# Outputs of the first four token tiles in two halves, with their norms a unit later, in a fused attention and mixture-of-experts kernel

## The edit

`outputs(0)` is issued in two halves of two tiles, the first in step 3 between the transposes of unit 4 and attend 3, the second in step 4 between the scores of unit 7 and the transposes of unit 5; it was one block in step 2. The statistics, `attended`, the statistics of the experts' input and `experts_input` of group 0 each stand one step later on VectorE, and so do the powers on GpSimd. `input_transposed(0)` stands behind the last unit on all three engines, and `logits(0)` behind the projection.

```diff
--- before.py
+++ after.py
@@ -381,8 +381,8 @@
                             pool.sem_inc(pool_past, 1)
                         pool.tensor_copy(ctxV[:, p - 2, :, :],
                                          ctxT[:, p - 2, :, bass.ds((b + 1) * M, M)]).then_inc(ctxV_ok, 1)
-                    if last and p in (3, 5):
-                        tail_power(0, (p - 3) // 2)
+                    if last and p in (4, 6):
+                        tail_power(0, (p - 4) // 2)
                     if last:
                         split_lo(*{1: (0,), 2: (1, 2), 3: (), 4: (3,), 5: (4,), 6: (5, 6, 7), 7: ()}[p])
                 if not last:
@@ -554,8 +554,6 @@
                         else:
                             values(b + 1, p - 5, Rb[:, :])
                         next_probabilities(p)
-                    if last and p == 7:
-                        input_transposed(0, S[:, 0, 1, :])
                     if not last:
                         qk_part(b + 1, p - 1, Rb[:, :])
                     if not with_values:
@@ -564,6 +562,7 @@
                         split_hi(*{1: (0, 1), 2: (2,), 3: (3,), 4: (4, 5), 5: (6, 7), 6: (8,)}[p])
                 o_part(b, UNITS - 1)
                 if last:
+                    input_transposed(0, S[:, 0, 1, :])
                     start_sum(0, S[:, 0, 1, :])
                     split_hi(9)
                     act.activation(spare[:], mhalf[:, 0:1], ACT.Gelu)
@@ -770,18 +769,20 @@
                     last = pe.transpose(bank[0:HEADS, t % CT * P:(t % CT + 1) * P], pn[:, t, :], ident[:, :])
                 last.then_inc(pnT_mm, 1)
 
-            def outputs(g):
+            def outputs(g, tiles=None):
 
                 pe.wait_ge(pnT_sb, g + 1)
                 if g:
                     pe.wait_ge(x1_ok, g)
-                for t in GROUPS[g]:
+                tiles = tiles or GROUPS[g]
+                for t in tiles:
                     if t % QT == 0:
                         pe.wait_ge(y_sb, t // QT + 1)
                     dst = Rb[:, t % CT * DIM:(t % CT + 1) * DIM]
                     pe.matmul(dst, yT[:, t * P:(t + 1) * P], ident[:, :], start=True, stop=False)
                     last = pe.matmul(dst, pnT[:, t % CT * P:(t % CT + 1) * P], NW[:, :], start=False, stop=True)
-                last.then_inc(y_mm, 1)
+                if tiles[-1] == GROUPS[g][-1]:
+                    last.then_inc(y_mm, 1)
 
             def input_transposed(c, bank):
 
@@ -818,12 +819,12 @@
 
                 for p in range(1, UNITS):
                     with_values = p in (1, 2) or p in (5, 6) and not last
-                    if last and p == 7:
-                        input_transposed(0, S[:, 0, 1, :])
                     if p + 3 < UNITS:
                         scores(b, p + 3, None)
                     elif not last:
                         scores(b + 1, p + 3 - UNITS, None)
+                    if last and p == 4:
+                        outputs(0, range(QT, CT))
                     if with_values:
 
                         if last and p == 2:
@@ -845,10 +846,10 @@
                         qk(b + 1, p - 1, Rb)
                     elif p == 1:
                         null_transposed(0, Rb)
-                    elif p == 2:
-                        outputs(0)
                     if not with_values:
                         next_transposes(p)
+                    if last and p == 3:
+                        outputs(0, range(0, QT))
                     attend(b, p)
                     if last and p in (5, 7):
                         null_transposed((p - 3) // 2, S[:, 0, 0, :])
@@ -859,8 +860,10 @@
                     transposes(b + 1, 1, None)
                     pe.wait_ge(qk_lo, UNITS * (b + 2) - 1)
                 if last:
+                    input_transposed(0, S[:, 0, 1, :])
+                project(b, S[:, 1, 0, :] if last else Rb)
+                if last:
                     logits(0)
-                project(b, S[:, 1, 0, :] if last else Rb)
                 if not last:
                     attend(b + 1, 0)
                     pe.wait_ge(y_sb, b + 1)
@@ -1206,18 +1209,18 @@
 
                         if p == 1:
                             null_transposed(0, Rb)
-                        elif p == 3:
+                        elif p == 4:
                             output_statistics(0)
-                        elif p == 4:
+                        elif p == 5:
                             attended(0)
-                        elif p == 5:
-                            input_statistics(0)
                             null_transposed(1, S[:, 0, 0, :])
                         elif p == 6:
+                            input_statistics(0)
+                        elif p == 7:
                             experts_input(0)
-                        elif p == 7:
-                            input_transposed(0, S[:, 0, 1, :])
                 o_part(b, UNITS - 1)
+                if last:
+                    input_transposed(0, S[:, 0, 1, :])
                 if not last:
                     maxima((b + 1, 3), (b + 1, 2))
                     probabilities(b + 1, 1)
```

## The computation

```python
# x (4, 256, 128), ctx_2048 (4, 256, 256); 16 heads of 64
q = _split_heads(jnp.einsum('bnd,df->bnf', x, Wq))      # x is normalized here
...
k = jnp.concatenate((nk, k), axis=-2)                   # one null key and value per head
v = jnp.concatenate((nv, v), axis=-2)
q = q * scale
sim = jnp.einsum('bhid,bhjd->bhij', q, k)
attn = jax.nn.softmax(sim, axis=-1)
out = jnp.einsum('bhij,bhjd->bhid', attn, v)
out = out.transpose(0, 2, 1, 3).reshape(b, -1, INNER)
out = jnp.einsum('bnf,fd->bnd', out, Wout)              # then norm, and x + out
...
logits = flat @ router_w.T + router_b                   # flat is x, normalized again
topk_vals, topk_idx = jax.lax.top_k(logits, TOP_K)
topk_w = jax.nn.softmax(topk_vals, axis=-1)
for e in range(n_exp):
    cw = jnp.sum(jnp.where(topk_idx == e, topk_w, 0.0), axis=-1)
    y = jax.nn.gelu(flat @ w1[e].T + b1[e], approximate=False)
    y = y @ w2[e].T + b2[e]
    out = out + y * cw[:, None]
```

## Where the time went without the edit

| | |
|---|---|
| median of three runs | 303.85 us (303.38 to 305.39) |
| profiled execution, its own time | 303.29 us |
| span of the profile | 301.4 us |
| granted TensorE clock, mean | 0.995 |
| PE busy | 282.2 us (94%) |
| DVE busy | 229.4 us (76%) |
| ACT busy | 217.3 us (72%) |
| POOL busy | 118.3 us (39%) |

### Its profile

The page is one execution under the profiler, slowest core; times in us unless marked ns, Lnnn a source line. Parts: engine busy times, 40 slices in busy tenths (PEclk is TensorE's granted clock), DMA queues, the critical chain, the costliest instruction groups (busy, mean ns, idle before and its releaser), DMA issues.

```text
span 301.4 us, 5992 instructions
## 1 busy us (share of the span) xinstructions
PE 282.2 (94%) x1958; PEld 228.4 (76%) x1958; DVE 229.4 (76%) x580; ACT 217.3 (72%) x574; POOL 118.3 (39%) x215
## 2 busy tenths in 40 slices
PE   5897999999999999999999995899999999999991
PEld 5886878787777878777778763588788887887880
DVE  2898697867467767468774739788999989399986
ACT  3767667877477776578774959669998877768960
POOL 2796395533235424235242468954311013010001
PEclk9999999999999999999999999999999999999997
DMA  7910600000000000000000020233121110221221
GB/s 214 390 67 1 207 7 2 0 2 0 2 0 0 0 0 0 0 0 0 0 0 0 2 72 0 79 132 128 49 65 43 36 35 0 71 70 39 70 70 35
DMA packets 7763, 14.23 MB, mean 47 GB/s; under 512 B 944, under 2 KB 1968, under 8 KB 7744
## 3 DMA queue, kind: packets, MB, share of 16 engines
q1 hardware_dynamic: 7456, 13.67, 14.0%
q10 hardware_dynamic: 288, 0.32, 0.3%
HBM read 13.43 MB, written 0.56 MB: 46 GB/s over the span
## 4 chain that ended last, share of the span: by engine, by line
PE 75%; DVE 14%; ACT 5%; issue 2%; POOL 1%; DMA 1%; SPq 1%; DVEq 0%; ACTq 0%; POOLq 0%
PE Rb L623 21%; PE S L623 14%; PE Tb L896 11%; PE Ob L676 9%; PE Tb L663 8%; PE S L651 8%; DVE QK L959 2%; PE Tb L623 1%; DVE big L959 1%; ACT Pr L457 1%; DMA V<-in_wq 1%; DVE xn L981 1%; DVE xn L974 1%; ACT V L589 1%; PE Rb L783 1%
## 5 line engine op out<-in xcount | busy, mean ns | idle before, releaser
L314 POOL TENSOR_SCALAR Pr<-Pr,rden 128x256 f32<-128x256 f32 x128 | 58.9, 479 | 89.6 <-DVE rden L1058 89.6
L457 ACT ACTIVATE Pr<-S,nm 128x256 f32<-128x256 f32 x128 | 58.8, 479 | 0.0
L589 ACT ACTIVATE V<-S,cols_sb 128x512 f32<-128x512 f32 x64 | 43.4, 690 | 12.6 <-PE S L623 7.5
L623 PE MATMUL S<-xn2T,big 128*128 128x512 f32 x192 | 46.5, 391 | 0.0
L959 DVE TENSOR_TENSOR QK<-V,QK 128x512 fp32r<-128x512 f32 x64 | 41.7, 698 | 4.4 <-ACT QK L595 4.3
L896 PE MATMUL Tb<-QK,big 128*128 128x512 f32 x180 | 43.7, 392 | 0.0
L623 PEld LDWEIGHTS S<-xn2T,big 128*128 128x128 f32 x192 | 35.8, 188 | 7.3
L1046 DVE TENSOR_REDUCE mx<-S 128x4 f32<-128x1024 f32 x32 | 39.1, 1223 | 2.2 <-PE S L651 0.8
L896 PEld LDWEIGHTS Tb<-QK,big 128*128 128x128 f32 x180 | 33.5, 188 | 7.3 <-issue 0.3
L595 ACT ACTIVATE QK<-V 128x512 fp32r<-128x512 f32 x64 | 38.8, 636 | 0.0
L663 PE MATMUL Tb<-ident,Pr 128*128 128x128 f32 x256 | 33.7, 274 | 3.4 <-POOL Pr L314 3.4
(11 more groups left out here) (166 smaller groups left out, 416.0 us busy)
## 6 DMA issues: line engine op xcount, KB each, us to landing
Wraw<-in_w_t SPq DMA_DIRECT2D x16, 256.0 KB, 2.9
Pr<-cw_scratch SPq DMA_DIRECT2D x16, 256.0 KB, 3.2
Wraw<-in_wv SPq DMA_DIRECT2D x2, 512.0 KB, 8.4
PT<-in_wk SPq DMA_DIRECT2D x1, 768.0 KB, 6.6
acc<-in_wout SPq DMA_DIRECT2D x1, 512.0 KB, 9.6
V<-in_wq SPq DMA_DIRECT2D x1, 384.0 KB, 5.0
x_sb<-in_x SPq DMA_DIRECT2D x1, 384.0 KB, 7.0
yT<-in_ctx_t SPq DMA_DIRECT2D x1, 384.0 KB, 7.9
```

The source lines that it names most:

```text
L314: last = pool.tensor_scalar(Pr[:, p % 2, h, q, :], Pr[:, p % 2, h, q, :], rden[:, p % 4, h * QT + q:h * QT + q + 1], 1.0, ALU.mult, ALU.mult)
L457: last = act.activation(Pr[:, p % 2, h, q, :], S[:, p % 2, h, q * M:(q + 1) * M], ACT.Exp, bias=nm[:, p % 4, i:i + 1], scale=SCALE, accum_ ...
L589: act.activation(Hf[:, f, :], Hb[f], ACT.Gelu, bias=b1_sb[:, place(u)[0] * FC + f:place(u)[0] * FC + f + 1]).then_inc(gelu_done, 1)
L623: last = pe.matmul(dst, a, b_, start=n == 0, stop=n == len(steps) - 1)
```

## On the chip

New time over old: 1.0194, so slower.

| | before | after |
|---|---|---|
| median of four runs | 304.62 us (303.38 to 306.26) | 310.72 us (309.05 to 311.63) |
| profiled execution, its own time | 303.29 us | 311.63 us |
| span of the profile | 301.4 us | 309.7 us |
| granted TensorE clock, mean | 0.995 | 0.973 |
| PE busy | 282.2 us | 288.6 us |

The ratio of the times is 1.0194, with a 95% interval of 1.0160 to 1.0227. So the kernel became 6.1 us slower at the medians.

The account below looks back on a forecast made before the run. ScalarE paces the last batch's units, but a VectorE chain of norms, then transpose, split and logits, ends the stage. Later norms and logits delay the first down product; PE is full after: 303.85 + 3.7 = 307.5 us, range 304.4 to 309.6.

Parts of the forecast that it names:

- The direction: Whole kernel: slower by over 1% was given chance 0.60, within 1% 0.32, faster by over 1% 0.08.
- The outputs no longer stop ScalarE for 3.1 us, but only 0.9 of it stay: Last batch: ScalarE waits about 0.5 and 1.3 us at the halves; exponentials of unit 7 end near 187.1, not 188.0.
- The last step of the norms moves by 3.0 us: Last batch, VectorE: scaling waits behind unit 7's sums, so the experts' input starts near 194.7 us rather than 191.66.
- The projection starts as before, at about 198.2 us: End of last batch, TensorE: projection follows the transposes and starts at about 198.2 us, against 198.01 before.
- The logits behind the projection make TensorE wait 1.7 us for the gates: After the projection: logits end at 202.6 instead of 198.1 us; TensorE waits 1.7 us at the gates' transposes.
- The sum: 3.7 us, and nothing won back: First down product moves from 206.89 to 210.7 us; PE is full from there, so 303.85 + 3.7 = 307.5 us.
- The step that failed: TensorE rows around the last batch's end: the forecast sum contains no term for a fall of the clock.
- The way to the other side: Half blocks hide in PE's waits for POOL, 1.0 and 1.6 us, norms slip little: about 302.5 us; no separate chance given.

## Review

### Why the prediction was wrong in size

The direction was right, and the new order of the work cost what was forecast or a little less. The time was not: 307.5 us were forecast with 309.6 as the upper bound, and the kernel took 310.72. The main cause of the measured 6.1 us is twofold, in about equal shares. TensorE ran at half clock for 13.6 us at the end of the last batch; with 20 products added that nobody reads, to keep it busy, the changed kernel took 307.76 us, so this is 3.0 us. The other 3.1 us are norms and router logits that come too late for the gates. The profiled run of the changed kernel was 1.5 us late before the change began; where starts are compared, this late start is taken off.

- **The outputs no longer stop ScalarE for 3.1 us, but only 0.9 of it stay.** Right. ScalarE waited 0.62 and 1.28 us at the two halves where 0.5 and 1.3 were forecast, and its exponentials of unit 7 ended at 188.4 us, 186.9 with the late start taken off, against 188.1 before, so 1.1 us stayed. The norms of the first four tiles began 3.1 us later than before where 3.3 were forecast: one step later they stand in VectorE's queue behind the sums of unit 7. The Trainium skill, "PSUM — Partial Sum Buffer", section "Engine vs sequencer instructions", says that the queues of ScalarE, VectorE and GpSimd are strictly first in, first out; the trace agrees, since the outputs' statistics ended at 184.9 us and the scaling waited until 189.0 behind the sums of unit 7 (188.5 to 189.1), though VectorE stood idle for 1.5 us just ahead of these sums.
- **The last step of the norms moves by 3.0 us.** Right: it started at 196.15 us, 194.7 with the late start taken off, against 191.66. With the clock held full it moved by 2.6 us.
- **The projection starts as before, at about 198.2 us.** Wrong: 201.19 us, or 199.7 with the late start of that profile taken off, since transposes, outputs and attend ahead of it ran at half clock. With TensorE kept busy it started at 198.67 us, 197.6 on the same scale. It then took 4.43 us, and 3.12 at full clock.
- **The logits behind the projection make TensorE wait 1.7 us for the gates.** Right: 1.68 us. The kernel before with only the tail of the change (transposes of the experts' input behind the last unit, logits behind the projection) took 306.49 us (ratio 1.0054) and has the same wait of 1.68 us, with the norms where they were. So the tail by itself put the first down product 2.5 us later.
- **The sum: 3.7 us, and nothing won back.** The first down product was to start 3.8 us later (the sum then takes 3.7); at full clock it started 3.1 us later, and the time was 1.0095 of before, 2.9 us. The forecast was too high by some 0.7 us there, as the projection, at full clock, started 0.6 us earlier than forecast. At the lower clock that product started 6.5 us later. The forecast also set out from 303.85 us, the median of three runs of the kernel before; with a fourth run it is 304.62. From the first down product on, 94.5 and 94.8 us are the same work, as forecast. The costs of the parts don't add: at full clock halves and later norms alone are 2.6 us at that product, the tail alone 2.5, both 3.1. With the projection ahead of them the logits start when it ends, 27.3 us behind the transposes of unit 3 with the old norms and 27.9 with the later ones, so the later norms cost little more there.
- **The step that failed is a term left out of the sum.** The durations of the kernel before, all taken at full clock, were used for TensorE throughout, and a fall of the clock stood at nothing without a reason, though the new order leaves TensorE less to do ahead of the transposes of unit 7. It waited 2.45 us there, from 188.57 to 191.02, for 0.83 before; the clock fell at 190.5, and rows up to 204.2 us ran at half clock. That term measured 3.0 us by the medians and 3.45 us at the first down product. In the kernel before TensorE idles in units 4 to 6 as well (1.9 of 4 us busy from 184 to 188 us), its longest wait in one piece being 1.6 us, and the clock stayed full. The Trainium skill, "TensorE: Matmul & The Clock Gate", section "What's actually happening", states that the throttled state is the default and that activity releases it; the runs agree, since products that nobody reads kept the clock full in this stretch in all three kernels where they were tried: the changed one, the one without the tail and the one with only the halves. The medians went from 310.72 to 307.76, from 307.86 to 306.26 and from 306.14 to 304.57 us. Only the first of these gains is clear of noise; the first down product started 3.45, 1.3 and 1.4 us earlier.
- **The way to the other side** (half blocks hidden in waits that TensorE had anyway, 302.5 us) did not come true. The halves did hide: alone and at full clock they cost 0.3 us at the medians (ratio 1.0006). But nothing was gained, since the norms, left in the step where they were, started 0.64 us later, not earlier.

How the low clock was brought on was shown only by filling the idle time. The fillings covered several waits at once, so which of them is the one that matters was not separated. The fall doesn't stand at one place of a wait either: it came 2.0 us into the wait of 2.45 us in the changed kernel, 1.1 us behind the end of the same wait in the kernel without the tail, and 0.7 us behind the end of a wait of 2.31 us in the kernel with only the halves.

### What to carry to other kernels

When a change packs TensorE's work more densely in one place and so leaves it idle longer in another, ask of the clock before the sum is made: durations of rows at full clock may not hold behind the new wait, and the price here was as large as that of all reordering. Ask who waits for a result, and not only what it takes to make it: the logits are 1.4 us of TensorE, but from their end to the gates VectorE needed 4.5 us (206.85 to 211.32 in the changed kernel), and TensorE waited for these. Split a change into its parts and measure each at full clock, as a low clock can make a part look dearer than it is (for the halves the first down product moved by 2.0 us, and by 0.6 at full clock).

### What was not expected of the hardware

The clock took long to come back. In the changed kernel it was at half from 190.5 to 204.2 us, although TensorE was busy 12.7 of those 13.6 us and had no gap after 193.4; in the kernel with only the halves it was at half from 188.5 to 195.3 us, and in the one without the tail from 191.6 to 201.9. These three stretches of 13.6, 6.8 and 10.2 us cost 3.45, 1.4 and 1.3 us at the first down product (each against the same kernel with TensorE kept busy), so the cost is not in proportion to their length. A likely reason, not tested by itself, is that part of the slower work lay in waits that were there anyway. Four runs of the changed kernel had mean clocks of 0.972 to 0.981, and the one with the highest was also the fastest, at 309.05 us.

The clock also fell far from the change. In the profiled run of the changed kernel with TensorE kept busy it was at half from 9 to 12 us, near the start, where the profile of the kernel before has the full clock and both have the same program. So a single run can carry a fall that has nothing to do with the change, and starts are better compared from a row close to it.
